# One load in two of a batch tile's fields is cut into a DMA of 120 partitions and a DMA of 8

**Profile.** How to read it: one execution, slowest core, us unless ns; L and a number is a source line. 1 busy time by engine, 2 the same in 40 slices (tenths; PEclk the granted TensorE clock), 3 DMA queues, 4 the chain that set the end, 5 groups by cost and what they waited for, 6 DMA issues and landing times.

```text
span 705.9 us, 11230 instructions
## 1 busy us (share of the span) xinstructions
PE 567.1 (80%) x4092; PEld 315.1 (45%) x4092; DVE 470.2 (67%) x586; ACT 228.4 (32%) x246; POOL 283.0 (40%) x158
## 2 busy tenths in 40 slices
PE   5989988886978878698777969789697887869880
PEld 3445553443534445363443536344353444436440
DVE  1756877675767767577675758667576776757771
ACT  3665332322323223233222332223232322323320
POOL 0000544344453443535444444434444444353550
PEclk9999999998999999989999999989999999999996
DMA  8977999999999999999999999999999999999995
GB/s 298 414 334 296 360 430 425 431 426 428 428 418 431 416 431 423 417 412 386 433 428 431 417 391 429 394 417 395 421 433 394 428 395 434 412 410 406 427 427 233
DMA packets 25364, 285.23 MB, mean 404 GB/s; under 512 B 2816, under 2 KB 2816, under 8 KB 7040
## 3 DMA queue, kind: packets, MB, share of 16 engines
q1 hardware_dynamic: 23760, 282.08, 96.2%
q10 hardware_dynamic: 1584, 2.88, 1.1%
HBM read 24.90 MB, written 260.05 MB: 404 GB/s over the span
## 4 chain that ended last, share of the span: by engine, by line
issue 45%; POOL 35%; PE 9%; DMA 4%; ACT 1%; DVE 1%; POOLq 1%; DVEq 0%; SPq 0%; ACTq 0%
POOL out_chunk L338 35%; PE proj L258 6%; DMA out_dram<-out_chunk 4%; PE turned L218 3%; DVE out_chunk L368 1%; PE turned L233 1%; ACT s_turned L297 1%; DMA v<-emb_dram 1%; ACT w_turned L288 1%; POOLq L335 1%; ACT out_chunk L305 0%; POOLq L347 0%; DVEq L108 0%; SPq L181 0%; DVEq L365 0%
## 5 line engine op out<-in xcount | busy, mean ns | idle before, releaser
L368 DVE TENSOR_TENSOR out_chunk<-proj,v 128x832 f32<-128x832 f32 (+11 forms) x586 | 470.2, 844 | 220.8 <-DMA out_dram<-out_chunk 115.5
L258 PE MATMUL proj<-w_turned,s_turned 64*128 64x320 f32 (+15 forms) x2944 | 527.2, 494 | 110.7 <-DVE out_chunk L368 75.9
L338 POOL TENSOR_TENSOR out_chunk<-out_chunk,v 128x640 f32<-128x640 f32 (+7 forms) x150 | 282.1, 1881 | 404.6 <-ACT out_chunk L305 404.6
L258 PEld LDWEIGHTS proj<-w_turned,s_turned 64*128 64x128 f32 x2944 | 262.9, 196 | 323.7 <-DVE out_chunk L368 145.0
L305 ACT COPY out_chunk<-proj 128x640 f32<-128x640 f32 (+7 forms) x150 | 135.3, 902 | 373.1 <-DMA out_dram<-out_chunk 198.3
L297 ACT COPY s_turned<-turned 128x1024 f32<-128x1024 f32 x64 | 65.0, 1016 | 68.0 <-PE turned L233 68.0
L233 PEld LDWEIGHTS turned<-identity,v 64*128 64x128 f32 x1024 | 43.9, 141 | 32.1 <-issue 27.2
L233 PE MATMUL turned<-identity,v 64*128 64x64 f32 x1024 | 43.7, 225 | 7.2 <-DMA v<-emb_dram 6.1
L288 ACT COPY w_turned<-turned 128x512 f32<-128x512 f32 x31 | 33.1, 1099 | 16.5 <-PE turned L218 16.4
L218 PE MATMUL turned<-identity,w_stage 128*128 128x128 f32 x124 | 20.6, 297 | 4.8 <-ACT s_turned L297 4.8
L218 PEld LDWEIGHTS turned<-identity,w_stage 128*128 128x128 f32 x124 | 14.0, 148 | 18.8 <-issue 18.7
## 6 DMA issues: line engine op xcount, KB each, us to landing
out_dram<-out_chunk SPq DMA_DIRECT2D x32, 2112.0 KB, 15.2
out_dram<-out_chunk SPq DMA_DIRECT2D x16, 2240.0 KB, 14.7
out_dram<-out_chunk SPq DMA_DIRECT2D x16, 2016.0 KB, 14.3
out_dram<-out_chunk SPq DMA_DIRECT2D x16, 1952.0 KB, 18.0
out_dram<-out_chunk SPq DMA_DIRECT2D x16, 1888.0 KB, 16.8
out_dram<-out_chunk SPq DMA_DIRECT2D x16, 1824.0 KB, 17.5
out_dram<-out_chunk SPq DMA_DIRECT2D x16, 1728.0 KB, 14.6
v<-emb_dram SPq DMA_DIRECT2D x15, 1024.0 KB, 17.2
```

The costliest lines, as they stand in the source:

```text
L258: last = pe.matmul(proj[:, t % UNITS, half, at * HD:(at + n) * HD], s_turned[rows, window // TURNED, window % TURNED, :], w_turned[rows, p ...
L338: nc.gpsimd.tensor_tensor(chunk, chunk, v[b][:, padded(j, n)], ALU.mult).then_inc(relief_ready, 1)
L368: last = nc.vector.tensor_tensor(by_parity(out_chunk[:, c % OUT_RING, to:to + n * D]), proj[:, t % UNITS, :, at * HD:(at + n) * HD], by_pa ...
```

**Starting point.**

| what | value |
|---|---|
| time, median of 3 (lowest to highest) | 707.52 us (706.95 to 709.76) |
| the profiled execution's own time | 708.01 us |
| its span | 705.9 us |
| busy: PE, DVE, POOL, ACT | 80%, 67%, 40%, 32% |
| DMA moved | 285.23 MB, mean 404 GB/s |
| of it written to HBM | 260.05 MB |
| queue q1 (all loads and stores issued by SyncE) | 96.2% of 16 engines' span |

**Reference program.**

```python
PAIRS = np.array(list(combinations(range(32), 2)), dtype=np.int32)
v_i = feature_emb[:, PAIRS[:, 0], :]
v_j = feature_emb[:, PAIRS[:, 1], :]
proj = jnp.einsum('bpd,ped->bpe', v_i, W)
return proj * v_j          # (2048, 496, 64) float32, 260 MB
```

**Change tried.** Of the 15 loads of a whole tile's fields, the 7 issued in tiles of parity b == 1 go as two DMAs: partitions 0 to 119 and partitions 120 to 127. Both add 16 to the same semaphore, and TensorE's wait for `v[0]` counts 32 for each load instead of 16. The bytes, their source and their destination are the same. The other 8 loads and all stores are as they were.

```diff
+V_SPLIT = [slice(0, 120), slice(120, 128)]
...
                     if c == (1 if is_first(r, b) else 0) and not last:
-                        sp.dma_start(v[1 - b][:, padded(0, F)], emb_rows[s + 1]).then_inc(v_loaded[1 - b], 16)
+                        for rows in V_SPLIT if b == 1 else [slice(0, P)]:
+                            sp.dma_start(v[1 - b][rows, padded(0, F)],
+                                         emb_rows[s + 1][rows]).then_inc(v_loaded[1 - b], 16)
...
                     nr, nb = following(r, b)
-                    pe.wait_ge(v_loaded[nb], (nr + nb) * 16)
+                    pe.wait_ge(v_loaded[nb], (nr + nb) * 16 * (1 if nb else len(V_SPLIT)))
```

**Estimate beforehand.** The prediction took the DMA engines to bound the kernel, one trailing engine setting the end: 6 us won less 2.3 us lost gives 3.7 us, with perhaps 1.8 us more from earlier stores, so 702.0 us, between 696.5 and 710.0.

**Outcome.** Change in run time: +0.72%.

The changed kernel takes 713.17 us (median of 4 runs, 712.37 to 713.56), where the kernel before took 707.24 us beside it (706.73 to 709.76). The ratio is 1.0072, with a 95% interval of 1.0043 to 1.0101: slower by 3 to 7 us. Timed again beside more runs of before it was 1.0086 (1.0057 to 1.0114). The forecast was 702.0 us, between 696.5 and 710.0. The profiled execution took 713.56 us, its span 711.5 us.

The account below looks back on a forecast made before the run.

Parts of the forecast that it names:

- What bounds the kernel: Whole run: all 16 DMA engines busy in mid-run; one trails the others by about 6 us and sets the end.
- How the rows are dealt out: Split loads: 120 rows go in eights to 15 engines, the last 8 rows singly to eight engines.
- Which engine is spared: Split loads: one engine spared 459 KB, about 18 us; if it is the trailing one, its 6 us go.
- The price of the row: Split loads: eight engines carry one row more in each of 7 loads, 2.3 us at 25 GB/s.
- other side: End of run: trailing engine gets a row more; end 2.3 to 3.8 us later, about 710.5 us; slower by over 0.5%: 0.16.
- The waits that were to end earlier: Mid-run: waits for stores end earlier, perhaps 1.8 us more won, an estimate.
- The second issue and the landing of the load: Split loads: second issue and 17.2 us to landing matter little, as the load is issued most of a tile ahead.

Follow-up runs that it names:

- a load in five DMAs: Against the changed kernel, the last 8 rows of each split load go as four DMAs of 2 rows instead of one of 8: 709.81 us, ratio 1.0023.

**Why the prediction was wrong.**

**What bounds the kernel: right, but its price was read from the tail alone.** The forecast read a DMA share of 1.01 in mid-run, waits of 115.5 and 198.3 us for stores, and one DMA engine that works alone in the last 6 us, and took it that this trailing engine sets the end. The landings confirm it and say more: that engine is 5.5 to 8 us late from tile 5 of 16 on, and each tile lasts 41.8 us because its share takes 41.8 us. So the 6 us of its tail, which the forecast took for the whole gain if that engine were spared, was no measure of it: eight rows of 309 ns fewer in seven loads would be up to 17 us, an estimate. No run takes rows off this engine, so that side is not shown.

**How the rows are dealt out: right.** Fifteen engines take eight rows each of the 120 and eight engines take one row of the 8: the queue has 49 small completion packets more, 7 for each of 7 split loads, which is 15 + 8 - 16.

**Which engine is spared: wrong, and this is the step that failed.** The forecast let the engine that is spared eight rows be the trailing one, said itself that no row showed which one trails, and counted 6 us won less 2.3 us lost. The trailing engine is one of the eight that carry a row more. Its rows can be counted in the trace: 8 in a load of the kernel before, 9 in a split load. **This is the main cause that the runs isolate, and about half of the loss: the engine that sets the pace of the kernel got more work.** With the same cut at row 120, but the last 8 rows in two DMAs of 4 that leave this engine its eight rows, the kernel took 1.0043 of the time before, and with the ninth row on it 1.0086, side by side: about 3.0 us against 6.1 us. The engine spared eight rows was one that already waited for it, and its free time gained nothing: with the DMA of 8 rows left out, so that one engine is spared and none has a row more, the kernel took 1.0025 (1.0002 to 1.0049) of the time before.

**The price of the row: right for the row, short for the whole.** The forecast's other side named just this case, with 2.3 to 3.8 us and 710.5 us, a time just outside its own range of 696.5 to 710.0 us. An undisturbed row is 309 ns and its completion 9 ns, 2.2 us in seven loads. With all 15 loads split every steady tile is longer by 0.28 us, about 2 us for seven. In the changed kernel's two profiles the ninth row took 309 to 592 ns, which makes 2.8 to 3.2 us of it, an estimate from five loads in each. Measured in all were 5.1 us (the profiles' spans: 5.6 us) and 6.1 us when repeated.

**What the forecast left out: that any other dealing costs something irregular.** Split into two DMAs of 64 rows, with eight rows on every engine, the kernel still took 1.0057 (1.0038 to 1.0077) of the time before, 4.0 us. Part lies in the first tiles, before one engine has fallen behind: 1.2 to 2.0 us more in tiles 1 and 2 in the kernels that split 7 loads, and 1.2 us with the DMA of 8 rows left out altogether. The rest is single packets of the trailing engine: in the changed kernel rows of up to 741 ns where most take 309, and in tiles 6, 8 and 9 a store packet of 949 to 1,092 ns where 629 is the median. With two halves some split loads had none of it (41.80 and 41.81 us a tile), so it isn't a fixed price of a second DMA, and with a load in five DMAs the time was only 1.0023 (0.9997 to 1.0049) of before. What lengthens those packets isn't settled, nor what makes tiles 1 and 2 longer, so the cause of about half of the loss stays open; a collision with the stores or loads of the other engines fits, but no run isolates it.

**The waits that were to end earlier: not there.** The forecast added 1.8 us for stores that land earlier in mid-run. The waits of VectorE and ScalarE for stores were 3.6 and 1.3 us longer in one profile of the changed kernel, and 1.9 us longer and 5.1 us shorter in another that was slower still, so their sums tell nothing of the loss. What would have had to get shorter is the trailing engine's share of a tile, as a buffer comes free only when that engine lands; it went from 41.8 us to 42.07 to 42.45 us in the tiles with a split load.

**The second issue and the landing of the load: right that they matter little.** No computing engine waits for the field load in mid-run in either trace; the only such wait is 6.1 us at the start, in both. And with a load in five DMAs, so four more issues, the kernel was faster than with two.

**What to carry to other kernels.**

A DMA whose rows don't divide over all 16 engines gives some of them a share and some none, so the gain or loss hangs on which engine is the late one, and not on the bytes. A lone engine at the end of the windows (share 0.06) tells that there is one, not which: find that out, by counting its packets or with a cheap run that loads a few engines only, before work is moved. Where one engine sets the pace, time taken off the others is worth nothing, and each row put on it is paid: 0.28 us a tile here for a row of 309 ns.

**What the runs showed of the hardware.**

One DMA engine of the sixteen is slower than the others with the stores while the kernel computes. In tile 12 of the kernel before its eight store packets of 16,128 bytes took 14 to 71 ns over the 601 ns that is the median of that size. Its period is 41.8 us a tile, while the eighth landing of the sixteen, not yet held back by the ring, has one of 40.2 to 40.5 us in tiles 2 to 4: some 1.5 us over its 64 store packets, or about 24 ns for each. Its rows of the load take 309 to 318 ns in that tile, and 309 is the median of all rows, so the extra time is in the stores. After the last matmul its packets run at the median (629 ns for 16,896 bytes), though it is still alone and late. It is one of the eight engines that carry the DMA of 8 rows; it carries nothing of the DMAs of 2 rows and nothing of those of 4.

The Trainium skill says in DMA: Bandwidth & Descriptors (Latency and other measured facts) that engines 7 and 15 are usually slower, and gives as a best guess a cause that belongs to the descriptors of software queues. If small DMAs go to the lowest-numbered engines, as the Trainium skill has it in the same page under Why a DMA increments its semaphore by 16 and not by 1, the runs put the slow one among engines 4 to 7, so engine 7 would fit and 15, the spared one, would not. The queues with loads and stores are hardware ones here (q1, q10), so that cause doesn't apply; the trace has no engine numbers to settle the rest.

Where stores give way to a load, store packets can take twice their time: in the kernel before, ahead of the load of tile 13, seven packets of 16,896 bytes took 617 ns over their 629, all on engines that have time to spare. On its trailing engine one such packet was stretched in tiles 5 to 14 (911 ns, in tile 10); in the changed kernel there were three, in tiles 6, 8 and 9.
